# One transfer for the column rows of both shifted planes, and one for each stored image

**Profiler page.** The page is one execution under the profiler, slowest core; times in us unless marked ns, Lnnn a source line. Parts: engine busy times, 40 slices in busy tenths (PEclk is TensorE's granted clock), DMA queues, the critical chain, the costliest instruction groups (busy, mean ns, idle before and its releaser), DMA issues. The chain is left out here.

```text
span 519.5 us, 10972 instructions
## 1 busy us (share of the span) xinstructions
PE 406.7 (78%) x4544; PEld 210.6 (41%) x4544; DVE 440.8 (85%) x426; ACT 316.4 (61%) x374; POOL 141.0 (27%) x46
## 2 busy tenths in 40 slices
PE   0327588999888988889897979798989898968540
PEld 0113244545454444535453535354544444435310
DVE  0615658799999999999999999979999999898863
ACT  3342548595858676767777776659485766362430
POOL 5000000003223232323232314032332323234335
PEclk9978799999999999999999999998999999896765
DMA  8888798989798999999999989898989978522254
GB/s 220 211 154 184 127 226 149 224 154 205 171 225 215 221 225 208 237 194 238 205 224 206 233 189 250 175 234 195 225 207 222 205 155 175 118 79 52 72 126 124
DMA packets 26834, 96.89 MB, mean 186 GB/s; under 512 B 8616, under 2 KB 9008, under 8 KB 26784
## 3 DMA queue, kind: packets, MB, share of 16 engines
q1 hardware_dynamic: 26784, 96.18, 82.3%
HBM read 27.82 MB, written 25.69 MB: 103 GB/s over the span
## 5 line engine op out<-in xcount | busy, mean ns | idle before, releaser
L435 POOL TENSOR_TENSOR res<-res,xin 128x1568 f32<-128x1568 f32 x32 | 133.4, 4167 | 372.6 <-DVE res L873 372.6
L1025 PE MATMUL cv<-planes,wl 64*64 64x385 f16 (+3 forms) x2304 | 183.2, 345 | 53.0 <-DMA planes<-pkbuf 29.9
L1025 PEld LDWEIGHTS cv<-planes,wl 64*64 64x64 f16 (+1 forms) x2304 | 89.8, 109 | 147.0 <-issue 76.0
L478 ACT ACTIVATE qb<-cv 128x784 f16<-128x784 f32 x96 | 78.8, 821 | 95.8 <-PE cv L1025 95.5
L799 DVE SCALAR_TENSOR_TENSOR xin<-cv,scale,xin 128x784 f32<-128x784 f32 x96 | 97.8, 1028 | 36.8 <-PE cv L1045 36.8
L810 DVE SCALAR_TENSOR_TENSOR xin<-qb,bscale,xin 128x1568 f32<-128x1568 f16 x48 | 89.5, 1864 | 1.3 <-ACT qb L478 0.8
L873 DVE SCALAR_TENSOR_TENSOR res<-half,obias 128x784 f32<-128x784 f32 x64 | 73.5, 1158 | 0.3
L859 DVE TENSOR_TENSOR half<-band 128x784 f32<-128x784 f32 x64 | 67.5, 1061 | 3.8 <-ACT band L488 3.8
L488 ACT ACTIVATE band<-lb,bias,inv 128x784 f32<-128x784 f32 x64 | 62.4, 998 | 6.0 <-PE lb L1158 5.8
L525 ACT ACTIVATE neg<-xin,nkbias 128x1568 f32<-128x1568 f32 x32 | 51.3, 1602 | 22.0 <-DVE xin L821 12.3
L821 DVE SCALAR_TENSOR_TENSOR xin<-neg,calpha,xin 128x1568 f32<-128x1568 f32 x32 | 58.9, 1842 | 5.3 <-ACT neg L525 5.2
(11 more groups left out here) (83 smaller groups left out, 296.9 us busy)
## 6 DMA issues: line engine op xcount, KB each, us to landing
out<-res SPq DMA_DIRECT2D x64, 392.0 KB, 4.8
xin<-in_x SPq DMA_DIRECT2D x30, 784.0 KB, 9.9
planes<-pkbuf SPq DMA_DIRECT2D x64, 217.0 KB, 8.7
planes<-planes SPq DMA_DIRECT2D x32, 434.0 KB, 4.1
planes<-pkbuf SPq DMA_DIRECT2D x128, 54.1 KB, 7.5
planes<-planes SPq DMA_DIRECT2D x32, 106.6 KB, 2.9
planes<-planes SPq DMA_DIRECT2D x32, 102.7 KB, 2.8
xin<-in_x SPq DMA_DIRECT2D x4, 392.0 KB, 6.0
```

The costliest lines, as they stand in the source:

```text
L435: nc.gpsimd.tensor_tensor(res[:, im, :], res[:, im, :], xin[:, l % SLOTS, im, :], ALU.add) \
L478: nc.scalar.activation(qb[:, 2 * j:2 * j + 2, :], cv[:, t:t + 2, 0:TN], ACT.Copy, scale=STEP / PACK).then_inc(s_q, 1)
L1025: return nc.tensor.matmul(cv[f * C:(f + 1) * C, t, 0:TN].rearrange("p (r w) -> p r w", w=W)[:, :, a:b], wl[rows, v, k, :], pl[rows, row:ro ...
```

**Starting point.**

- time, median of 3 runs: 523.87 us (520.96 to 528.75)
- the profiled execution: 521.31 us, its span 519.5 us
- VectorE busy: 440.8 us, 85% of the span
- TensorE busy: 406.7 us, 78%
- ScalarE busy: 316.4 us, 61%
- GpSimd busy: 141.0 us, 27%
- hardware DMA queue: 26784 packets, 96.18 MB, 82.3% of the 16 engines' span

**Computes.**

```python
# layer 0: three 3x3 convolutions of the signs of x, two of them of shifted signs
out  = sign(x + bias0)
out1 = conv3x3(out, scale0 * sign(w0))
out2 = conv3x3(shift4(out, 1), scale1 * sign(w1))
out3 = conv3x3(shift4(out, 3), scale2 * sign(w2))
x    = prelu(batchnorm(out1 + out2 + out3) + x + bias1) + bias2

def shift4(x, amt):          # four groups of 16 channels
    x1, x2, x3, x4 = split(x, 4, axis=1)
    return concat([roll(x1, amt, axis=2), roll(x2, -amt, axis=2),    # rows
                   roll(x3, amt, axis=3), roll(x4, -amt, axis=3)])   # columns

# layer 1: Haar transform, 1x1 convolution, spatial and channel attention,
# 1x1 convolution, inverse Haar transform, plus its input
```

**Patch.** One transfer of 16 partitions with two runs each writes the columns of both shifted planes: the outer step of its destination is one plane, that of its source the difference of the two shifts. It has a semaphore of its own, `s_cols`; the row shifts keep theirs. The column transfers of both planes stand ahead of the first store of their pair. A store moves one whole image from all 128 partitions in one transfer. For each pair 22 issues stand in the queue in place of 28. The first and last pairs are changed in the same way.

```diff
+        s_cols = [sem(f"s_cols{pp}") for pp in range(2)]
...
+        def twice(ap, step):
+
+            part, run = ap.ap
+            return bass.AP(ap.tensor, ap.offset, [part, [step, 2], run])
+
+        H_PLANE = ROWS * RS
...
-                        sp.wait_ge(s_st[im], 32 * (pair - SLOTS) + 32)
+                        sp.wait_ge(s_st[im], 16 * (pair - SLOTS) + 16)
...
-            def column_shifts(pair, v):
+            def column_shifts(pair):
 
                 if not live(pair):
                     return
-                s, pp = SHIFT[v], pair % 2
-                free_plane(pair, v)
-                for g, of in ((2, X0 - s), (3, X0 + s)):
+                pp = pair % 2
+                sp.wait_ge(s_pk, 2 * pair + 2)
+                free_plane(pair, 2)
+                for g, step in ((2, -1), (3, 1)):
                     for f in range(2):
                         to = (1 + f * HH) * RS + X0
-                        sp.dma_start(planes[g * GROUP:(g + 1) * GROUP, pp, v, to:to + RUN],
-                                     pk[f * C + g * GROUP:f * C + (g + 1) * GROUP, pp, of:of + RUN]) \
-                          .then_inc(s_roll[pp][v - 1], 16)
+                        dst = planes[g * GROUP:(g + 1) * GROUP, pp, 1, to:to + RUN]
+                        of = X0 + step * SHIFT[1]
+                        src = pk[f * C + g * GROUP:f * C + (g + 1) * GROUP, pp, of:of + RUN]
+                        sp.dma_start(twice(dst, H_PLANE), twice(src, step * (SHIFT[2] - SHIFT[1]))) \
+                          .then_inc(s_cols[pp], 16)
...
-                sp.wait_ge(s_roll[pp][v - 1], 128 * (pair // 2) + 128)
+                sp.wait_ge(s_cols[pp], 64 * (pair // 2) + 64)
+                sp.wait_ge(s_roll[pp][v - 1], 64 * (pair // 2) + 64)
...
-                for f in range(2):
-                    sp.dma_start(ov[f][:, 2 * pair + im:2 * pair + im + 1, :],
-                                 res[f * C:(f + 1) * C, im:im + 1, :]).then_inc(s_st[im], 16)
+                sp.dma_start(ov[:, :, 2 * pair + im, :], res[:, im, :]).then_inc(s_st[im], 16)
...
             for p in range(4, PAIRS - 2):
                 base_plane(p)
-                column_shifts(p, 1)
+                column_shifts(p)
                 store(p - 4, 0)
-                column_shifts(p, 2)
                 row_shifts(p, 1)
                 store(p - 4, 1)
                 row_shifts(p, 2)
...
-                    for v in (1, 2):
-                        dve.wait_ge(s_roll[pp][v - 1], 128 * (pair // 2))
+                    dve.wait_ge(s_cols[pp], 64 * (pair // 2))
...
-                    dve.wait_ge(s_st[im], 32 * l)
+                    dve.wait_ge(s_st[im], 16 * l)
```

More of the change, by code:

```diff
@@ L332, in _ @@
             load(1)
-            column_shifts(0, 1)
-            column_shifts(0, 2)
+            column_shifts(0)
             row_shifts(0, 1)
@@ L341, in _ @@
             base_plane(1)
-            column_shifts(1, 1)
-            column_shifts(1, 2)
+            column_shifts(1)
             row_shifts(1, 1)
@@ L349, in _ @@
             base_plane(2)
-            column_shifts(2, 1)
-            column_shifts(2, 2)
+            column_shifts(2)
             row_shifts(2, 1)
@@ L357, in _ @@
             base_plane(3)
-            column_shifts(3, 1)
-            column_shifts(3, 2)
+            column_shifts(3)
             row_shifts(3, 1)
@@ L378, in _ @@
             base_plane(PAIRS - 2)
-            column_shifts(PAIRS - 2, 1)
+            column_shifts(PAIRS - 2)
             store(PAIRS - 6, 0)
-            column_shifts(PAIRS - 2, 2)
             row_shifts(PAIRS - 2, 1)
@@ L387, in _ @@
             base_plane(PAIRS - 1)
-            column_shifts(PAIRS - 1, 1)
+            column_shifts(PAIRS - 1)
             store(PAIRS - 5, 0)
-            column_shifts(PAIRS - 1, 2)
             row_shifts(PAIRS - 1, 1)
@@ L404, in _ @@
             for im in range(2):
-                sp.wait_ge(s_st[im], 32 * PAIRS)
+                sp.wait_ge(s_st[im], 16 * PAIRS)
         @block.gpsimd
```

**Predicted.** VectorE was taken to bound the steady stretch. From 523.9 us, 7 us came off for 0.6 us over some 13 pairs, with perhaps another microsecond in the first pairs: about 517 us, predicted as 517.5 us, between 509 and 526.

**Effect.** New time over old: 1.612, so slower.

The changed kernel takes 842.34 us (841.11 to 844.71, 4 runs) against 525.76 us before (520.96 to 528.75, 4 runs): the ratio is 1.612, with a 95% interval of 1.605 to 1.619. The change makes the kernel slower by 61%. Ratios here compare fast executions alone, since a kernel can also run some per cent slower in a second state, and so they differ a little from the quotient of two medians. The profiled execution took 841.11 us, its span 839.3 us.

A forecast was written before the change was run, and what follows sets the result against it.

The forecast's parts named there:

- the change removes issues, not bytes: DMA queue, each pair: eight column issues of 2.65 and 4.26 us become four, reaching the row shifts about 4 us earlier.
- The way to the other side: DMA engines: shifted planes land about 1 us later per pair, kernel about 537 us; slower by over 2% given 0.06.
- a reason for a smaller gain: Steady stretch: not all of the 4 us arrive, as busy DMA engines move the same bytes.
- the only road: VectorE at line 799 waits 10.5 us for TensorE's sums, TensorE 14.1 us for shifted planes; shorter issuing helps only there.
- stores drain late and few: End of the kernel: little gain comes from the stores there; no size given.
- four column issues take 2.7 us: DMA queue: a two-run issue costs what a one-run issue does, some 0.66 us, so four take 2.7 us.
- the merged store's issue takes 1.3 us: DMA queue: issue costs half of 2.53 us like a same-size load, against 1.74 us for two half stores.
- 0.6 us over 13 pairs: Steady part: gain of half of VectorE's 1.2 us wait per pair, put at 7 us in all.
- the further microsecond for the first pairs: Pipeline fill: fewer issues for the first pairs may give another microsecond.
- The gain of 7 us from reaching the row shifts earlier: Steady part: row shifts issued about 4 us earlier per pair cut VectorE's wait by 0.6 us, 7 us in all.
- Taking the store from between the two planes' columns: DMA queue: the store waiting for GpSimd no longer stands between the two planes' columns; no size of its own.
- VectorE set the pace before: Steady stretch, 150 to 400 us: VectorE busy 239.4 of 250 us, so at most 10.6 us, or 4.3%, can be won.

**Why the prediction was wrong.**

The forecast was 517.5 us (509 to 526), with a chance of 0.06 for slower by over 2%. It came out at 842.34 us, against 525.76 before.

**The main cause** is the destination of the merged store. Its outermost step counts 2, the two halves of a picture, and the store then runs on 2 of the 16 DMA engines. When only stores are left, the busy share of the engines is 0.13 at 52 GB/s. The merged store alone made the kernel before take 825.73 us. Half stores of the same count and bytes as before, only written with an outermost step of 2, took 848.12 us in one run; with 4 it was 621.7 us, with a busy share of 0.25 at the end; with 16 it was 522.02 us, as long as the kernel before (521.7). The page "DMA: Bandwidth & Descriptors" of the Trainium skill states the rule in its section "Why a DMA increments its semaphore by 16 and not by 1": the number of engines used is the largest one up to 16 that divides the count of the slowest dimension above 1 in both access patterns. The traces agree, at 0.13 for 2 and 0.25 for 4.

**How two busy engines cost 23 us a pair.** Every other transfer still spreads over all engines and is complete only when its parts on the two loaded ones have landed. The landing records show this for the copies of the first shifted plane to the upper partitions, sixteen landings for each copy. In the changed kernel, from the fifth pair on, fourteen came within 1.5 us of the first and the last two 11.4 to 13.7 us after it; before, all sixteen came within 1.7 us. TensorE waits for that plane.

An estimate for one loaded engine, from rows: two images of 784 KB on two engines are 128 packets of 6272 bytes for each, at a median of 245 ns, 31.4 us a pair. All else took an engine about 19.1 us before: the hardware queue's busy share of 0.933 (200 to 400 us) of a period of 27.5 us, less 16 store packets at the 408 ns mean of that size. The sum is 50.5 us, and the measured period is 50.4 us. With four engines the same sum gives 15.7 + 19.1 = 34.8 us, and 34.8 us was measured. That it fits to a tenth is in part luck: in the trace after, all else takes 21.9 us on the average engine, and with that the sum is some 3 us too long.

The eleven periods from the fifth pair to the last base plane took 246 us longer than before. The other 74 us of the span were lost behind it, in the last 172 us in place of 98: ten images still had to be stored there, which at 784 KB and 52 GB/s is an estimated 154 us.

**Step by step.** The prediction said that "the change removes issues, not bytes", and took the transfers to stay as they were. This is the step that failed: the bytes were the same, 96.17 MB against 96.18, and so were the packets that carry them, but their spread over the engines was not. The diff shows it in the order of the dimensions, and the prediction did not look there.

The way to the other side was named, that "a merged transfer spreads worse over the DMA engines", but sized at 1 us a pair without a row for it, as if a plane landed a little later. Measured were 22.9 us a pair. With the DMA engines at 93 to 94% before, a share taken from fourteen of them and laid on two could not hide; that row was read only as a reason for a smaller gain. The path was the one that the prediction had named as the only road, TensorE's weight loads waiting for shifted planes: 14.1 us from 150 to 400 us before, 112.2 us after. That stores drain late and few, so that little comes from the end, failed with the same step: 74 us were lost there.

That four column issues take 2.7 us was right: 2.66 us. That the merged store's issue takes 1.3 us, like a load's, was wrong: 0.6 us, which changed nothing. The sum itself is a little off, as 0.6 us over 13 pairs is 7.8 us and not 7, and the further microsecond for the first pairs is not in its 517 us; neither bears on the miss.

The gain of 7 us from reaching the row shifts earlier was wrong in its sign. With the merged columns and the old half stores the kernel took 533.03 us against 521.7, a ratio of 1.0185 (1.0112 to 1.0258). The time saved in issuing turned into waiting for the base plane: SyncE waited 78.5 us for it in all in place of 27.8. Taking the store from between the two planes' columns was counted as a small help, yet that order alone, with single transfers, made the kernel 1.2% slower (0.4 to 1.9%). The column packets then took 299 ns in place of 236 on average. The likely reading is that they follow the base plane's more closely on full engines and delay it, but no run separates this, so that stays an argument.

That VectorE set the pace before, with at most 4.3% to win, stands as a reading of the old profile. It bounds what a change can give, not what it can take.

**What to carry to other kernels.**

Before two transfers are merged into one, read the outermost dimension of both sides of the new one: merging over an axis of 2 can leave 14 of 16 DMA engines without work. A DMA share of 0.13 or 0.25 at a steady rate, in a stretch where one kind of transfer is left, is the sign of it. And look at how busy the DMA engines are before issues are saved: here, at 93 to 94%, the merged columns gained nothing, the queue waited for a landing instead (78.5 us in place of 27.8), and a closer order of the same issues cost 1.2%.

**What the runs showed of the hardware.**

- A store of 784 KB on two engines moved at 52 GB/s, 26 GB/s for each; half stores on four moved at 97 GB/s in all.
- The number of engines can be counted in the small packets. With nothing changed but the outermost step of the 64 half stores, the packets under 512 bytes fell from 8616 to 7720 for a step of 2 (64 times 14), to 7848 for 4 (64 times 12), and stayed at 8616 for 16.
- Such stores also held up the issuing: the four row shifts behind them took 12.70 us to issue in one pair, and a single one up to 11.5 us, where their median is 0.59 us.
- With no store between the column transfers of the two planes, packets of 3460 bytes took 299 ns on average in place of 236, and 356 ns as two runs of one transfer, with the same bytes and the same number of packets.
